# Causal attention between a convolution block and experts: the mask of the maxima moved from TensorE to VectorE, with a new order of the stacks in DRAM

### What is the reference?

```python
x = conv_block(x)                          # non-local block: softmax(theta^T phi) g, then a 1x1 product, plus x
t = tokens(x)                              # 16 x 512 x 256
qkv = (layernorm(t) @ w_qkv + b_qkv).reshape(B, T, 16, 48).transpose(0, 2, 1, 3)
q, k, v = split(qkv, 3)                    # 16 heads of 16
scores = einsum('bhqd,bhkd->bhqk', q, k) * 16 ** -0.5
scores = where(tril(ones((512, 512))), scores, -inf)
attn = einsum('bhqk,bhkd->bhqd', softmax(scores), v)
t = t + attn.reshape(B, T, 256) @ w_out + b_out
t = t + experts(layernorm(t))              # gate softmax over 8 experts, top 128 tokens of each, gelu MLP
```

### What does the change do?

The parts of queries and keys are stored to DRAM by twelve transfers per image instead of one, in the order in which the attention stacks them, and a half of a stack is loaded by four transfers instead of twelve. The rows of maxima get two buffers, each with its own semaphore. The two bf16 mask products per fill are dropped; VectorE adds a mask held in SBUF and takes the maximum in one `tensor_tensor_reduce` per block of scores (8 instructions per 5 fills), straight into the tile that is transposed, and the four small instructions that gathered the maxima are dropped. The gate product has its weights stationary (32 columns of which 8 are used) and its result is turned back by one more copy and transpose.

```diff
-    qk_v = keep.qk_dram.rearrange("b (o t) s (h d) n -> b o t s d h n", o=2, d=DK)
     pairs = slice(half * HEADS // 4, (half + 1) * HEADS // 4)
     for x in range(2):
-        for n, terms in enumerate(QK_TERMS):
-            for o, (part, dst) in enumerate(zip(terms, (q, k))):
-                row = x * SIDE + n * DK
-                sp.dma_start(dst[row:row + DK, pairs, :].bitcast(F32), qk_v[b, o, half, part][:, x::2, :])\
-                    .then_inc(loaded, 16)
+        for o, dst in enumerate((q, k)):
+            sp.dma_start(dst[x * SIDE:x * SIDE + SCORE_ROWS, pairs, :].bitcast(F32),
+                         keep.qk_dram[b, half, o, x].rearrange("r (y n) -> r y n", n=N)).then_inc(loaded, 16)
...
+            pool.memset(keep.wgT[:, :, :], 0.0)
+            link(pool.memset(keep.future[:, :], 0.0))
+            link(pool.affine_select(out=keep.ident[:, :], in_=keep.ident[:, :], compare_op=ALU.not_equal, fill=1.0,
+                                    base=0, pattern=[[-1, P]], channel_multiplier=1))
+            pool.affine_select(out=keep.future[:, N - P:N], in_=keep.future[:, N - P:N], compare_op=ALU.is_ge,
+                               fill=MASKED, base=0, pattern=[[-1, P]], channel_multiplier=1).then_inc(s_const, 1)
...
+            for i, dst in enumerate((keep.wq, keep.wk)):
+                for half in range(2):
+                    for x in range(2):
+                        nc.vector.tensor_copy(by_rank(dst[0], half, x), heads_of(qkv_raw[:, :, :], half, x, i))
+                        nc.vector.tensor_copy(by_rank(qk_rows[:, i:i + 1, :], half, x),
+                                              heads_of(qkv_row.unsqueeze(1), half, x, i))
...
-        parts_v = keep.qk_dram.rearrange("b t s p n -> b p (t s) n")
+        parts_v = keep.qk_dram.rearrange("b h o x (t r) (y n) -> b h o t x (r y) n", t=len(QK_TERMS), n=N)
...
                 sp.wait_ge(s.qk_read, 4 * b + 4)
-                sp.dma_start(parts_v[b], parts[:, :, :, :].rearrange("p t s n -> p (t s) n").bitcast(F32))\
-                    .then_inc(s.parts_stored, 16)
+                for i in range(4):
+                    for n, terms in enumerate(QK_TERMS):
+                        sp.dma_start(parts_v[b, i % 2, i // 2, n], parts[:, i, terms[i // 2], :].bitcast(F32))\
+                            .then_inc(s.parts_stored, 16)
...
-                    act.wait_ge(s.parts_stored, 16 * b)
+                    act.wait_ge(s.parts_stored, STORED * b)
...
-        pmax = m.sb("pmax", [P, UNIT, FILLS * NB])
         mx = m.sb("mx", [P, SQ])
         mxT = m.sb("mxT", [P, SQ])
-        mrow = m.sb("mrow", [P, MAX_PARTS, SQ], F32R)
+        mrow = [m.sb(f"mrow{i}", [P, MAX_PARTS, SQ], F32R) for i in range(2)]
...
+        gateT = m.sb("gateT", [P, P])
+        spare = [m.sb(f"sums_seen{i}", [P, N], BF16) for i in range(4)]
...
-        gate_ps = back_ps[:, 0, 0:NB * E].rearrange("p (t e) -> p t e", e=E)
+        gateT_ps, gate_bank = back_ps[:, 0, 0:P], back_ps[:, 1, 0:P]
+        gate_ps = gate_bank.rearrange("p (t e) -> p t e", e=EC)[:, :, 0:E]
...
-                                     mrow[i * SQ:i * SQ + SQ // 2, part, :].bitcast(F32)).then_inc(s.mrow_loaded, 16)
+                                     mrow[quad % 2][i * SQ:i * SQ + SQ // 2, part, :].bitcast(F32))\
+                            .then_inc(mrow_loaded[quad % 2], 16)
...
-                    pe.wait_ge(qk_loaded[slot][half], 16 * 4 * len(QK_TERMS) * turn)
+                    pe.wait_ge(qk_loaded[slot][half], 16 * 4 * turn)
                 if past(b, 1) or j * FILLS + f >= 2:
                     pe.wait_ge(s.max_done, n - 1)
                 x, fill = of_quad(j, f)
                 rows = slice(x * SIDE, x * SIDE + SCORE_ROWS)
                 for y, t, col in MAX_FILLS[fill]:
                     pair = j // 2 * 2 + y
-                    pe.matmul(s1_ps[:, x, col:col + (t + 1) * P], qst[slot][rows, pair, t * P:(t + 1) * P],
-                              kst[slot][rows, pair, 0:(t + 1) * P], start=(col == 0), stop=False)
-
-            def mask_max(j, f):
-
-                x, fill = of_quad(j, f)
-                rows = slice(x * SIDE, (x + 1) * SIDE)
-                ends = [col + (t + 1) * P for _, t, col in MAX_FILLS[fill]]
-                size = N // 2 if len(ends) == 2 and ends[1] - ends[0] == N // 2 else P
-                block = s1_ps[:, x, :].rearrange("p (k n) -> p k n", n=size)[:, -len(ends):, size - P:size]
-                pe.matmul(block, keep.pick[rows, 0, :], keep.mask[rows, 0, 0:len(ends), :], start=False, stop=False)
-                pe.matmul(block[:, :, SIDE:P], keep.pick[rows, 1, :], keep.mask[rows, 1, 0:len(ends), SIDE:P],
-                          start=False, stop=True).then_inc(s.s1_done, 1)
+                    mm = pe.matmul(s1_ps[:, x, col:col + (t + 1) * P], qst[slot][rows, pair, t * P:(t + 1) * P],
+                                   kst[slot][rows, pair, 0:(t + 1) * P], start=True, stop=True)
+                mm.then_inc(s.s1_done, 1)
 
             def scores(b, slot, j, f):
 
@@ -916,7 +911,7 @@
                 if isinstance(b, int) and b == 1 and j == 0 and f == 0:
                     pe.wait_ge(s.minus_ones, 2)
                 if j % 2 == 0 and f == 0:
-                    pe.wait_ge(s.mrow_loaded, ROW_LOADS * (QUADS * b + j // 2 + 1))
+                    pe.wait_ge(mrow_loaded[j // 2 % 2], ROW_LOADS * (QUADS // 2 * b + j // 4 + 1))
                 if past(b, 1) or j * FILLS + f >= 2:
                     pe.wait_ge(s.e_done, n - 1)
                 x, fill = of_quad(j, f)
@@ -979,24 +974,28 @@
                     mm.then_inc(s.u2T_done, 1)
                 else:
                     pe.wait_ge(s.u2T_ready, b + 1)
-                    for t in range(NB):
-                        for k in range(KC):
-                            mm = pe.matmul(gate_ps[:, t, :], u2T[:, k, t * P:(t + 1) * P], keep.wgT[:, k, :],
+                    for k in range(KC):
+                        for t in range(NB):
+                            mm = pe.matmul(gateT_ps[t * EC:(t + 1) * EC, :], keep.wgT[:, k, :], u2T[:, k, t * P:(t + 1) * P],
                                            start=(k == 0), stop=(k == KC - 1))
-                    mm.then_inc(s.gate_done, 1)
+                    mm.then_inc(s.gateT_done, 1)
+
+            def turn_gates(b):
+                pe.wait_ge(s.gateT_ready, b + 1)
+                pe.transpose(gate_bank, gateT[:, :], keep.ident[:, :]).then_inc(s.gate_done, 1)
...
                 for f in range(FILLS):
                     if j + LEAD < PAIRS or more:
                         find_max(*ahead(b, slot, turn, j), f)
                     scores(b, slot, j, f)
-                    if j + LEAD < PAIRS or more:
-                        mask_max(ahead(b, slot, turn, j)[3], f)
                     if (j % 2, f) in PV_BESIDE:
                         if j >= 2:
                             values(b, slot, turn, j // 2 - 1, PV_BESIDE[j % 2, f])
                         elif past(b, 1):
                             values(b - 1, 1 - slot, turn - 1 + slot, QUADS - 1, PV_BESIDE[j % 2, f])
+                if j == 0 and past(b, 2):
+                    turn_gates(b - 2)
...
+                elif piece == 2:
+                    act.wait_ge(s.gateT_done, b + 1)
+                    nc.scalar.copy(gateT[:, :], gateT_ps).then_inc(s.gateT_ready, 1)
...
             def find_max(b, j, f):
-                dve.wait_ge(s.s1_done, FILLS * (PAIRS * b + j) + f + 1)
-                nc.vector.tensor_reduce(pmax[:, j % UNIT, f * NB:(f + 1) * NB],
-                                        s1_ps[:, (j * FILLS + f) % 2, :].rearrange("p (k n) -> p k n", n=P),
-                                        AX.X, ALU.max).then_inc(s.max_done, 1)
+                wait_apart(dve, s.s1_done, FILLS * (PAIRS * b + j) + f + 1, keep.passed)
+                x, fill = of_quad(j, f)
+                for n, (y, t, col) in enumerate(MAX_FILLS[fill]):
+                    size, at = (t + 1) * P, (2 * x + y) * NB + t
+                    last = nc.vector.tensor_tensor_reduce(spare[2 * x + n][:, 0:size], s1_ps[:, x, col:col + size],
+                                                          keep.future[:, N - size:N], 1.0, MASKED, ALU.add, ALU.max,
+                                                          mx[:, at:at + 1])
+                last.then_inc(s.max_done, 1)
 
             def quad_max(b, quad):
 
                 unit = QUADS * b + quad
                 dve.wait_ge(s.max_done, FILLS * 2 * (unit + 1))
-                link = chain(dve, s.max_step, 3, unit)
-                half = slice(quad % 2 * 2, quad % 2 * 2 + 2)
-                of = pmax[:, half, :].rearrange("p a (c k) -> p (a c) k", k=NB).rearrange("p (f x) k -> p f x k", x=2)
-                to = mx[:, 0:SQ // 2].rearrange("p (x y t) -> p x y t", x=2, t=NB)
-                nc.vector.tensor_reduce(to[:, :, :, 3].rearrange("p x y -> p y x"), of[:, 0:4:3, :, :], AX.X, ALU.max)
```

(72 more changed lines are left out.)

### What did one profiled run look like?

How to read it: one execution, slowest core, us unless ns; L and a number is a source line. 1 busy time by engine, 2 the same in 40 slices (tenths; PEclk the granted TensorE clock), 3 DMA queues, 4 the chain that set the end, 5 groups by cost and what they waited for, 6 DMA issues and landing times. The chain is left out here.

```text
span 2268.2 us, 40383 instructions
## 1 busy us (share of the span) xinstructions
PE 2037.2 (90%) x13479; PEld 1502.5 (66%) x13479; DVE 1295.0 (57%) x2906; ACT 990.4 (44%) x1698; POOL 718.3 (32%) x1058
## 2 busy tenths in 40 slices
PE   6999999778998998989898997199999999999996
PEld 3667666544555555555555554188888988989885
DVE  3666566455666666666666662755555555454543
ACT  1455445314444444444444443155445354454530
POOL 3232223122222222222222222224344443544422
PEclk9999999856778777778878778599999999999997
DMA  2354455756656556566666531313243342433257
GB/s 61 137 170 148 168 181 166 179 123 93 105 98 111 102 95 104 86 102 106 114 98 105 104 62 47 102 22 73 56 82 68 61 89 39 84 66 63 49 126 217
DMA packets 162441, 230.46 MB, mean 102 GB/s; under 512 B 24333, under 2 KB 90390, under 8 KB 162327
## 3 DMA queue, kind: packets, MB, share of 16 engines
q1 hardware_dynamic: 136404, 194.47, 37.5%
q0 software_dynamic: 24576, 33.57, 9.2%
q10 hardware_dynamic: 1348, 0.93, 0.1%
HBM read 127.20 MB, written 100.66 MB: 100 GB/s over the span
## 5 line engine op out<-in xcount | busy, mean ns | idle before, releaser
L1050 ACT ACTIVATE prob<-s_ps 128x512 f32<-128x512 f32 x640 | 370.4, 598 | 465.1 <-PE s_ps L926 460.1
L1068 DVE TENSOR_REDUCE pmax<-s_ps 128x4 f32<-128x512 f32 x640 | 421.6, 685 | 241.8 <-PE s_ps L910 239.3
L1215 POOL TENSOR_SCALAR_AFFINE_SELECT prob<-prob 128x256 f32<-128x256 f32 (+1 forms) x640 | 232.6, 364 | 647.8 <-ACT prob L1050 640.6
L899 PE MATMUL s_ps<-k_stack,q_stack 48*128 48x512 f32 (+3 forms) x1024 | 350.1, 442 | 89.3 <-DVE pmax L1068 69.5
L899 PEld LDWEIGHTS s_ps<-k_stack,q_stack 48*128 48x128 f32 x1024 | 200.2, 240 | 298.4 <-DVE pmax L1068 209.2
L926 PE MATMUL s_ps<-q_stack,k_stack 50*128 50x256 f32 (+3 forms) x1024 | 383.3, 448 | 2.2 <-ACT prob L1050 2.2
L1452 PE MATMUL out_ps<-w_part,h_part 128*128 128x256 f32 x3072 | 366.5, 280 | 10.5 <-DVE out_part L1597 10.5
L1436 PE MATMUL h_ps<-exT_part,w_part 128*128 128x512 f32 x1536 | 362.9, 396 | 9.3 <-DVE exT_part L1552 6.9
L1452 PEld LDWEIGHTS out_ps<-w_part,h_part 128*128 128x128 f32 x3072 | 358.9, 189 | 12.0 <-DVE out_part L1597 11.9
L1396 POOL DMA_INDIRECT acc<-out,rows x128 | 206.0, 1609 | 418.3 <-DVE out L1600 312.4
L1436 PEld LDWEIGHTS h_ps<-exT_part,w_part 128*128 128x128 f32 x1536 | 288.9, 190 | 72.2 <-DVE exT_part L1552 7.6
(11 more groups left out here) (194 smaller groups left out, 2505.4 us busy)
## 6 DMA issues: line engine op xcount, KB each, us to landing
qk_dram<-qk_parts SPq DMA_DIRECT2D x16, 2048.0 KB, 7.3
q_stack<-qk_dram SPq DMA_DIRECT2D x192, 128.0 KB, 9.8
k_stack<-qk_dram SPq DMA_DIRECT2D x192, 128.0 KB, 10.3
v_dram<-v_out SPq DMA_DIRECT2D x16, 1024.0 KB, 5.0
v<-v_dram SPq DMA_DIRECT2D x16, 1024.0 KB, 11.5
w_raw<-in_W SPq DMA_DIRECT2D x16, 1024.0 KB, 5.7
x_in<-in_x SPq DMA_DIRECT2D x16, 512.0 KB, 5.7
acc<-x1b SPq DMA_DIRECT2D x16, 512.0 KB, 2.9
```

What stands on the lines that cost most here:

```text
L899: pe.matmul(s1_ps[:, x, col:col + (t + 1) * P], qst[slot][rows, pair, t * P:(t + 1) * P], kst[slot][rows, pair, 0:(t + 1) * P], start=(col ...
L1050: nc.scalar.activation(prob[:, j % SLOTS, f, :], s2_ps[:, (j * FILLS + f) % 2, :], ACT.Exp, scale=DK ** -0.5).then_inc(s.e_done, 1)
L1068: nc.vector.tensor_reduce(pmax[:, j % UNIT, f * NB:(f + 1) * NB], s1_ps[:, (j * FILLS + f) % 2, :].rearrange("p (k n) -> p k n", n=P), AX. ...
L1215: nc.gpsimd.affine_select(out=block, in_=block, compare_op=ALU.is_ge, fill=0.0, base=0, pattern=[[0, len(cols)], [1, P]][2 - len(block.sha ...
```

### What were the times without the change?

| what | before |
|---|---|
| median of three runs | 2279.2 us |
| the profiled execution: its own time | 2270.24 us |
| the profiled execution: its span | 2268.2 us |
| TensorE matmul busy | 2037.2 us (90%) |
| TensorE weight load busy | 1502.5 us (66%) |
| VectorE busy | 1295.0 us (57%) |
| ScalarE busy | 990.4 us (44%) |
| GpSimd busy | 718.3 us (32%) |
| mean granted TensorE clock | 0.874 of full speed |
| maxima reduced by VectorE: first and last start | 468.6 us and 1359.7 us |

### What happened to the run time?

The changed kernel took 2968.1 us (median of four runs, 2967.3 to 2983.7) against 2280.0 us for the kernel before on the same chip: a ratio of 1.307, with a 95% interval of 1.300 to 1.313. It is 688 us slower; the forecast was 154 us faster. Two more executions of it on record took 2979.1 and 2994.6 us. The profiled ones took 2983.7 and 2270.2 us.

What follows compares the result with a forecast made beforehand. The prediction took VectorE to become the fuller engine of the attention, with a floor of 1.03 us a fill; at an assumed 1.2, 0.24 x 640 = 154 us come off 2279, giving 2125 us, range 2055 to 2210.

Steps and rivals of the forecast that it cites:

- the twelve stores of an image: Storing the parts of queries and keys: with the heavier preparation, a few microseconds, left out of the sum.
- The removed products: Attention, TensorE: mask products dropped, 0.56 us a fill or 78 us in 200; 0.24 us a fill reaches the end.
- the lower clock: TensorE with more gaps may be granted a clock below 0.77, which stretches its remaining 104 us of work.
- the fuller engine: Attention before the change: matmuls busy 182.4 of 200 us, VectorE 129.1; VectorE was to become the fuller one.
- the 209.2 us: Attention: idle time of the score product's loads on TensorE until a maximum was done.
- VectorE's price: Attention: eight instructions in five fills take 3.90 us, 0.78 us a fill where the reduction takes 0.68.
- the doubled price: Combined add and maximum costs twice a plain instruction: 1.56 us a fill, kernel near 2515 us; slower at all had 0.08.
- The floor of 1.03 us a fill: Attention: VectorE's 143 us of work in what were 200 us; not expected to be reached, 1.2 us taken.
- The second buffer: Second buffer of maxima in the attention: takes away a wait of about 14 us in 200.
- the lighter loads: Stack loads in the attention: may return the few microseconds of the stores and preparation; no size of their own.

### Why was the prediction wrong?

**The main cause: a store on two DMA engines.** The prediction said that the twelve stores of an image, with the heavier preparation of the weights, would cost a few microseconds that could be left out. This is the step that failed, and it alone turns the sign. Each new store writes 128 rows of 2 KB to a place in DRAM described as two sides by 64 rows. While the stores ran, the DMA share was 0.13, as much as two engines of sixteen, with two packets under way at a time, at 51 GB/s, where the single store before ran at a share of 0.89 and 321 GB/s. SyncE spent 4.85 us on each issue instead of 0.37, and twelve of them filled 58 us. ScalarE, which may write the next image's parts only when the stores have landed, waited 702 us in all, and an image took 71.6 us instead of 25.6: 46 us times the 15 intervals is 690 us. After the last image the attention's first maximum came 57 us later still (69.8 us behind ScalarE's last write instead of 12.9). Together that is the 747.7 us by which the attention began late in the profiled executions, of which it gave 42 us back. When each store was cut into its two sides, 24 transfers of 64 rows in place of 12 of two by 64, with the same bytes in the same places, the kernel went from 2968.1 to 2242.0 us. That shows the cause: neither the number of transfers nor the bytes nor the order in DRAM, but a slowest dimension of two on the side of the DRAM. Nor is it the 128 rows that a store reads on the other side, as the single store before read as many. Even so mended the kernel is only 36 us faster than the one before (2277.9 us beside it), not 154: a second step failed too.

The Trainium skill, DMA: Bandwidth & Descriptors, section "Why a DMA increments its semaphore by 16 and not by 1", says that a DMA uses the largest number of engines up to 16 that divides the slowest dimension of both of its sides. By that rule the store of 128 partitions to two sides gets 2 and the one of 64 rows gets 16; the share of 0.13 agrees. The same page of the Trainium skill, section "Rules for kernel authors", asks for a dimension that is a multiple of 16 outermost.

**The removed products, 154 us by the sum.** This is the second step that failed. The prediction took 0.56 us a fill of mask products off TensorE, which in 200 us was to leave 104 of its 182 busy us, and expected 0.24 us a fill (154 us) to reach the end. But the records of matmuls overlap: in us 800 to 1000 of the kernel before the groups of matmuls add up to 330.8 us, in which the engine is busy for 182.4, so 78 us of records are not 78 us of the engine's time. The runs show it. With each store cut into its two sides and a plain reduction on VectorE in both, the kernel takes 2224.5 us with the products on TensorE and 2225.3 without them and without any mask. In us 600 to 1200 TensorE was busy for 553.3 us for 460 fills with them, and for 543.3 us for 452 fills without: 1.20 us a fill both times, though 241.7 us of records were gone. The other products took longer (those for the maxima 446 instead of 422 ns), the loads of their weights waited longer for VectorE (325.5 instead of 281.5 us), and the granted clock was lower, 0.73 instead of 0.82. The prediction had named the lower clock as a risk.

How much is the clock's can be estimated from the same two traces. The clock stood at its lower level, 1.2 GHz, for 37% of us 600 to 1200 with the products and for 54% without. By the starts of ScalarE's exponentials, one a fill, a fill took 1.60 us at the lower level and 1.18 us at 2.4 GHz with the products, 1.58 and 1.12 us without. So at the same shares of the two levels the products were worth about 0.05 us a fill, some 30 us, and the longer time at the lower level took that back. This is a rough estimate, as fills that straddle a change of the clock blur it; by the starts of VectorE's or TensorE's instructions it comes out between 15 and 40 us. It leaves most of the forecast 154 us to the overlap and the waits, not to the clock.

**What bounds the attention.** The prediction saw TensorE as the fuller engine, with VectorE and TensorE waiting for each other. The waits were real (the 209.2 us that it names beside figures of a 200 us stretch are of the whole kernel). Neither engine's busy time alone set the pace.

**VectorE's price, 0.78 us a fill.** The page after has 456.1 us for 640 fills, 0.71 us, without the reads of the accumulator of 83 ns that overlap their ends; the four sizes took 688, 553, 418 and 286 ns against the 679, 551, 424 and 296 that the prediction had from plain instructions. Consecutive instructions overlap by up to 0.08 us; by their own lengths five fills take 3.89 us, where the prediction had 3.90. This term was right, and the doubled price that it feared did not come. (Its price for that case is off: with 37 us of other work in 139 fills, 1.56 us become 1.83 and not 1.8, which is 0.39 and not 0.37 us a fill more than before, and 2529 us.) Yet the move cost time: with each store cut in two and the mask added on VectorE the kernel takes 2242.0 us, and with the plain reduction and no mask at all 2225.3. That is 17 us, 0.03 us a fill. The floor of 1.03 us a fill never came into play: with the mask on VectorE and the stores cut in two, a fill took 1.31 us (838.5 us from the first maximum to the last, over 640 fills). Halving the columns that VectorE looks at took 164.5 us from its busy time and 49.5 us from the kernel, so its leg of the round trip between the two engines is paid in part; the granted clock was higher in that run (0.81 instead of 0.76), and may have a share in it. What else sets the 1.31 us, the two banks or the fixed order with its lumps of other products, was not tried.

**The second buffer, 14 us in 200.** The wait existed, 57.3 us over the whole kernel before. With the mask on TensorE, the stores cut in two and all else of the change in place, a single buffer waits only 23.1 us, and going back to it cost 7.9 us in the median (2232.5 instead of 2224.5 us), with overlapping runs. The part that the prediction set against the stores as a possible return, the lighter loads, is among what gave the most: with two buffers that kernel is 53 us below the one before, and the attention's maxima take 817.9 us from first to last instead of 891.1. How much is due to each of the loads, the order in DRAM and the gate product was not separated.

### What carries over to other kernels?

Before a transfer is called cheap, write down the shape of both of its sides with the slowest dimension first: a reordered destination can leave two entries there, and here the same bytes then took several times as long. Its marks in this profile were a DMA share near 2/16 and an issue that lasts microseconds. And before the busy time of a group of matmuls enters a sum, add up all groups of a stretch: where they come to more than the engine's own busy time (330.8 against 182.4 us here), their records overlap, and taking one group away need not free as much. Where two engines wait for each other as well, look for which wait would end sooner without it.

### What did the hardware show that was not expected?

- With the transfers on two DMA engines and twelve in a row, the issue itself lasted about as long as 256 KB take at 51 GB/s (5.1 us): 4850 ns in the median and 9803 at most, against 474 ns in the median for 128 KB of 64 rows.
- The granted clock fell when work was taken away: 0.82 with the mask products, 0.73 without them, over us 600 to 1200 and at the same total time of the kernel. Both are means over a stretch in which the clock stood now at 1.2 GHz (0.5), now at 2.4 GHz (1.0); TensorE was idle for 46.7 us of it with them and for 56.7 us without. Over the whole kernel the four executions with them had 0.884 to 0.891, the four without 0.858 to 0.862.
- Taking away 241.7 us of matmul records in that stretch left TensorE's busy time at 1.20 us a fill. The groups of matmuls add up to 1028 us in it with the mask products and to 812 without, for 553.3 and 543.3 us in which the engine was busy.
- In the projections of the changed kernel, which stood waiting for stores, the clock was 0.69 (us 150 to 850), against 0.97 before (us 150 to 450).
- VectorE's add with a maximum is recorded as two instructions, the second an accumulator read of 83 ns. It begins about 0.08 us before the first one's recorded end, so a block of 512 columns holds VectorE for about 0.69 us in all.
